# Ranking work split between the thirds of five shared expert slots, and projection weights issued two pairs ahead

### What is the reference?

```python
# layer norm, then a Mamba-2 mixer (64 heads of 64, state 128, chunk 256)
zxbcdt = layernorm(x) @ in_proj_w.T          # 2048 -> 8512 columns: z, x, B, C, dt
xBC = silu(causal_conv1d(xBC, conv_w, conv_b))
y = ssd(x, B, C, softplus(dt + dt_bias), -exp(A_log), D)
x = x + gated_rmsnorm(y, z, norm_w) @ out_proj_w.T
# layer norm, then 16 routed experts of width 768, top 4, and one shared expert
scores = sigmoid(x @ router_w.T)
_, topk_idx = top_k(scores + e_bias, 4)
topk_w = scores[topk_idx]; topk_w = topk_w / topk_w.sum()
out = sum_e combine[:, e] * (silu(g_e) * u_e @ down_e.T) + shared(x)
```

### What was edited?

GpSimd issues the loads of the first two ring reuses (tiles 6 and 7) ahead of its loop, and in loop i the loads of pair i+2 in place of pair i+1. The ring stays at six tiles, and a load still waits for the tile six earlier. In the expert stage the ordering is cut into three functions that VectorE runs at three points of slot 1; the places, one-hots, table sums and slots move to other points of slots 2 to 5, and the four table products of TensorE move from slots 2 and 3 to slots 3 and 4.

```diff
@@ pool (mixer)
+        for n in (6, 7):
+            load_w(n)
         for i in range(1, 32):
...
             for half in range(2):
-                if i + 1 < 32:
-                    load_w(2 + half + 2 * (i + 1))
+                if i + 2 < 32:
+                    load_w(2 + half + 2 * (i + 2))
@@ pe (experts)
             gate(i, 1, 0)
+            if i in (3, 4):
+                tables(2 * i - 6)
             if ahead:
                 xtrans(s, 1)
             gate(i, 1, 1)
@@
-            if i in (2, 3):
-                tables(2 * i - 4)
             if i >= 1:
                 down(i - 1)
             htrans(i, 2)
             if i == 0:
                 ranks()
-            if i in (2, 3):
-                tables(2 * i - 3)
+            if i in (3, 4):
+                tables(2 * i - 5)
@@ dve (experts); order() is cut, in this order, into order_counts(), order_streams(), order_tiles()
         for i in range(NT):
             if i == 0:
                 choose_a()
-            if i == 2:
-                places()
-                one_hot(0)
-            if i == 3:
-                take_table(1)
-                one_hot(2)
-            if i == 4:
-                take_table(3)
-                slots()
             mul(i, 0)
             if i == 0:
                 choose_b()
             if i == 1:
-                order()
+                order_counts()
+            if i == 2:
+                places()
+            if i == 5:
+                slots()
             if i >= 8:
                 choose_weight(i - 8)
             ht_ev(i, 0)
+            if i == 1:
+                order_streams()
+            if i in (3, 4):
+                take_table(2 * i - 6)
+                one_hot(2 * i - 5)
             mul(i, 1)
             ht_ev(i, 1)
+            if i == 1:
+                order_tiles()
             mul(i, 2)
             if i == 0:
                 weights()
-            if i in (2, 3):
-                take_table(2 * i - 4)
             if i >= 1:
                 y_ev(i - 1)
             ht_ev(i, 2)
-            if i in (2, 3):
-                one_hot(2 * i - 3)
+            if i == 2:
+                one_hot(0)
+            if i in (3, 4):
+                take_table(2 * i - 5)
+            if i == 3:
+                one_hot(2)
```

More of the change, by code:

```diff
@@ L1605, in weights, with order_counts @@
             vector.tensor_mul(cw[:, :, :], cw[:, :, :], _bc(ssum[:, :], 2, 16)).then_inc(s_cw, 1)
-        def order():
+        def order_counts():
             vector.wait_ge(s_rnk, 1)
@@ L1623, in order, with order_streams @@
             vector.wait_ge(s_v.h, m)
+        def order_streams():
             Tm, N23, fit, T = cut[:, 0:1], cut[:, 1:2], cut[:, 2:3], cut[:, 3:4]
@@ L1669, in order, with order_tiles @@
             vector.wait_ge(s_v.h, m)
+        def order_tiles():
             m = s_v.up(vector.tensor_tensor(
```

### Where does the old version spend its time?

One profiled execution on the slowest core, in us unless ns is written; L12 is line 12 of the kernel. 1 busy time (PEld: TensorE's weight loads), 2 busy tenths in 40 slices (PEclk: granted clock), 3 DMA queues, 4 the chain that ended last, 5 costly groups with the idle time before them and its releaser, 6 DMA issues.

```text
span 2484.9 us, 35592 instructions; the slowest of 8 cores (2449.4 to 2484.9 us)
## 1 busy us (share of the span) xinstructions
PE 2147.4 (86%) x11962; PEld 1024.3 (41%) x11962; DVE 1118.0 (45%) x2013; ACT 969.5 (39%) x1611; POOL 552.4 (22%) x557
## 2 busy tenths in 40 slices
PE   4779999999999999879987999988888886777967
PEld 2334444444444444334443444444343333333433
DVE  6478888887878888322345322211111111111211
ACT  4657877777777777200020122222121211111211
POOL 0102322222222221101001124333333321323322
PEclk9889999999999999889988999989989988888989
DMA  8999999999999997998986598999999999897983
GB/s 231 165 116 129 126 128 129 126 128 129 125 126 127 129 124 110 213 159 131 205 281 144 120 195 179 198 192 195 199 198 195 190 177 228 152 241 149 225 164 55
DMA packets 109728, 405.89 MB, mean 163 GB/s; under 512 B 34720, under 2 KB 51488, under 8 KB 92128
## 3 DMA queue, kind: packets, MB, share of 16 engines
q0 software_dynamic: 91136, 338.35, 82.9%
q1 hardware_dynamic: 18416, 65.25, 8.6%
HBM read 1015.83 MB, written 155.78 MB: 471 GB/s over the span
## 4 chain that ended last, share of the span: by engine, by line
PE 49%; DMA 37%; DVE 5%; issue 4%; another core or an unknown queue 2%; ACT 2%; POOL 1%; DVEq 0%; SPq 0%; ACTq 0%; POOLq 0%
PE pq L432 14%; DMA PD<-wdn,g_wrb 13%; PE pq L1383 13%; DMA wt<-w1p 13%; PE pS L1446 5%; PE pY L1446 5%; PE pS L1086 4%; DMA PG<-wgb,g_wrb 4%; PE pq L1086 3%; DMA PG<-wc,g_wrb 2%; DMA g_xln2f<-w2t 2%; DMA xf<-xin 2%; DMA xres<-xin 1%; PE pT L1408 1%
## 5 line engine op out<-in xcount | busy, mean ns | idle before, releaser
L432 PE MATMUL pq<-xln,wt 128*128 128x512 bf16 x3184 | 728.7, 383 | 23.6 <-DMA wt<-w1p 20.1
L1383 PE MATMUL pq<-PG,xTm 128*128 128x512 bf16 x2256 | 552.3, 394 | 87.4 <-DMA PG<-wgb,g_wrb 73.3
L432 PEld LDWEIGHTS pq<-xln,wt 128*128 128x128 bf16 x3184 | 302.2, 99 | 377.3 <-issue 56.7
L1383 PEld LDWEIGHTS pq<-PG,xTm 128*128 128x128 bf16 x2256 | 217.1, 101 | 319.8 <-issue 122.0
L821 DVE SCALAR_TENSOR_TENSOR acc<-raw,cw,acc 128x1024 f32<-128x1024 bf16 x192 | 303.4, 1580 | 21.8 <-ACT acc L644 8.1
L1446 PE MATMUL pS<-PD,hTm 128*128 128x512 bf16 x660 | 213.2, 407 | 84.6 <-DMA PD<-wdn,g_wrb 83.0
L380 POOL TENSOR_TENSOR accq<-accq,g 128x1024 f32<-128x1024 f32 x32 | 100.2, 3130 | 670.0 <-PE pq L432 532.5
L1548 DVE COPY hTm<-pT 128x256 bf16<-128x256 bf16 x165 | 47.6, 288 | 392.4 <-PE pT L1394 392.3
L1446 PE MATMUL pY<-PD,hTm 128*128 128x512 bf16 x660 | 210.5, 402 | 0.0
L1559 DVE TENSOR_SCALAR yb<-pY,wsel 128x1024 f32<-128x1024 f32 x47 | 60.3, 1284 | 326.8 <-PE pY L1446 320.6
L1494 ACT ACTIVATE sgm<-pq 128x256 bf16<-128x256 f32 x165 | 63.4, 384 | 363.9 <-PE pq L1383 363.9
(11 more groups left out here) (241 smaller groups left out, 2477.3 us busy)
## 6 DMA issues: line engine op xcount, KB each, us to landing
wc<-wga POOLq DMA_DIRECT2D x128, 512.0 KB, 46.1
wt<-w1p POOLq DMA_DIRECT2D x66, 512.0 KB, 37.8
xf<-xin SPq DMA_DIRECT2D x16, 1024.0 KB, 10.6
wc<-wsx POOLq DMA_DIRECT2D x18, 512.0 KB, 46.7
g_xln2f<-w2t POOLq DMA_DIRECT2D x8, 1024.0 KB, 36.7
xres<-xin SPq DMA_DIRECT2D x32, 256.0 KB, 9.4
w2b<-w2t POOLq DMA_DIRECT2D x8, 1024.0 KB, 38.5
out<-x2sb SPq DMA_DIRECT2D x8, 1024.0 KB, 9.4
```

What stands on the lines that cost most here:

```text
L432: mm = tensor.matmul(pq[q % 2][0:m, 0:b - a], w[:, kc, 0:m], xln[:, kc, a:b], start=(kc == 0), stop=(kc == KC - 1))
L1383: mm = tensor.matmul(pgu[(3 * i + j) % 2][:, :], src[:, kc, :], PG[P][:, j, 512 * kc:512 * kc + 512], start=(kc == 0), stop=(kc == KC - 1))
```

### How long did it take before?

| what | value |
|---|---|
| time, median of 3 (us) | 2474.26 (2472.91 to 2484.37) |
| profiled execution, its own time (us) | 2486.43 |
| its span, slowest core (us) | 2484.9 (cores 2449.4 to 2484.9) |
| PE busy | 2147.4 us, 86% |
| VectorE busy | 1118.0 us, 45% |
| DMA queue q0, share of 16 engines | 82.9% |
| weight tile wt<-w1p, issue to landing, median | 37.8 us (66 loads, 512 KB each) |
| PE waits for routed down and gate weights | 83.0 and 73.3 us |
| the chain, at 1462.16 us | 32.20 us of DMA PD<-wdn |

### What did the forecast say?

It took TensorE and the DMA queue as both nearly full in the mixer, and VectorE as holding TensorE up in the shared slots. 10 + 14 + 2 = 26 us takes 2474 to 2448 us; it took 2451, range 2434 to 2470.

### What happened to the run time?

Change in run time: -1.0%.

The changed kernel takes 0.9899 of the time before (95% interval 0.986 to 0.9939), timed on one chip. From 2474.26 us that ratio gives 2449 us; the undisturbed runs read 2449.98, 2454.23 and 2456.66 us, against 2472.39 to 2484.37 us before. Some executions of either kernel run longer, with a lower clock on one die; the times compared here are of the others, called undisturbed.

The account below looks back on a forecast made before the run.

Parts of the forecast that it names:

- 14 us of waits for VectorE: Shared slots: of TensorE's 24.6 us of waits for VectorE, 14 us go.
- 2 us of slow clock after them: Shared slots: about 2 of the 3 us of slow clock shown by the chain go with the waits.
- about 8 us of waits in slot 1: Shared slot 1: it still holds more VectorE work than fits, so about 8 of 24.6 us of waits stay.
- a few us in slots 3 and 4: Shared slots 3 and 4: a few us of residual stall are added.
- 10 of the 20.1 us of waits for weight tiles: Mixer: earlier loads remove 10 of TensorE's 20.1 us of waits for projection weights, limited by the full DMA queue.
- 3 us off for losses in the routed slots: Routed slots: part of a busier TensorE is lost to waits there, so 2451 us is taken in place of 2448.
- the gain reaches the end: Kernel end: the gain arrives there, since the first down-weight reload starts only when the last shared down product is finished.
- the prediction took about 28: Mixer: a pair of tiles is issued nearly one pair of projections earlier, about 28 us, against a median landing of 37.8 us.
- a wait that reflects the rate of the queue only moves: Mixer: with the same bytes in a full DMA queue, such waits move; 10 of the 20.1 us were counted as gain.
- The rival: Out-projection and first routed loads wait some 15 us more for DMA, VectorE late for every third: 2490 us; chance of slower 0.05.
- the later start of the gathers: Shared slots: the later slots' start should not hurt, as the gathers are first used in slot 7; no size given.

### Why the time fell as predicted, and where one term is not confirmed

The kernels were timed on three chips: the change itself on the first, parts of it on a second and a third, with the kernel before on each.

**The main cause of the gain is the shared slots**, in which TensorE (three gate/up products, or thirds, and a down product a slot) waits for VectorE less. The prediction took 16 us there: 14 us of waits for VectorE and 2 us of slow clock after them. Measured on the first chip: from the last out-projection matmul to the first routed gate the kernel before took 180.1 us and the changed one 164.6 us (means of eight cores), 15.5 us less. TensorE's waits for VectorE fell from 24.6 to 11.6 us, 13 us; the rest is less slow clock behind the stalls, where 32 matmuls had taken 8.90 and 8.38 us against 7.07 us elsewhere. In the 3.5 us behind a stall of 6.09 us the granted clock was 0.50, the lower of its two levels (1.2 GHz of 2.4), and 1.00 from 0.6 us later on; it had fallen while TensorE stood idle (a mean of 0.72 in four us of that stall). Behind the shorter stalls that are left (2.55 us) it is 0.50 as well, for about 2.5 us. With the ranking steps moved and the weight loads left as they were, the kernel took 0.9893 of the time before (0.9845 to 0.9941) on the third chip, and with both it took 0.9911 (0.9871 to 0.9952). There the ranking steps are the whole of the timed gain, within the measurement.

**Why pieces help.** TensorE's transposes wait for one multiply at a time, and each piece of ranking holds back only the multiply behind it. The last steps of the second piece, in the changed kernel's trace from the third chip (core 0, VectorE's timeline), stand like this:

```profile
1254.49 0.23 DVE L1650 TENSOR_SCALAR late<-cex,cut 128x16 f32<-128x16 f32 x1 [0.20 <-issue]
1254.64 0.23 DVE L1651 TENSOR_SCALAR gtT<-cex,cut 128x16 f32<-128x16 f32 x1
1254.77 0.23 DVE L1652 SCALAR_TENSOR_TENSOR n<-cex,cut,two 128x16 f32<-128x16 f32 x1
...
1256.27 0.18 DVE L1664 TENSOR_TENSOR pre<-pre,dA 128x16 f32<-128x16 f32 x1
1256.55 0.17 DVE L1666 TENSOR_TENSOR pre<-pre,late 128x16 f32<-128x16 f32 x1
1256.83 0.17 DVE L1668 TENSOR_TENSOR pre<-pre,dA 128x16 f32<-128x16 f32 x1
1257.11 0.23 DVE L1670 SCALAR_TENSOR_TENSOR cex<-pre,cut,cex 128x16 f32<-128x16 f32 x1
1257.51 0.42 DVE L1543 TENSOR_TENSOR hm<-sgm,pq 128x256 bf16<-128x256 bf16 x1 [0.17 <-DVE cex L1670]
```

In the lower rows each small step starts 0.28 us after the one it waits for, and the multiply (hm) stands right behind the last. So what a piece costs TensorE goes by its number of steps. The Trainium skill, in "VectorE: DVE Perf Modes", "Rules for kernel authors", advises for chained operations to reduce their count and not their semaphores. The change reduces neither, and the traces agree in that the total stays: VectorE is busy 1118.0 us with 2013 instructions before and 1117.0 us with 2013 after. No run here reduced the count. On the semaphores the trace differs for steps as small as these: the upper three rows have no wait between them and start 0.15 and 0.13 us apart, against 0.28 us with one.

**What was off inside that term.** The prediction left about 8 us of waits in slot 1 and a few us in slots 3 and 4. Measured, slot 1 keeps one wait of 3.3 us (the second piece, 24 small steps in 5.6 us, is too long for a third of 3.5 us of matmul), slot 0 keeps 1.2 us, and slots 3 and 4 keep 3.5 and 3.6 us, where the one-hots of 24 instructions stand between two multiplies. The total was nearly right (13 us went, 14 were predicted), its places were not.

**What the weight loads gave is not confirmed.** The prediction counted 10 of the 20.1 us of waits for weight tiles, took 3 us off for losses in the routed slots, and let the rest reach the end. At the end of the mixer they brought twice that on the first chip (985.2 to 965.3 us), since waits fell from a mean of 16.8 to 4.6 us a core and fewer matmuls ran after a stall. On the third chip, where the kernel before had waited for weight tiles for only 3.0 us a core, they ended the mixer 4.8 us earlier and brought next to nothing at the end of the kernel: the mean span of a core was 2404.9 us with them and 2405.3 us without them, ranking steps moved in both. So the step "the gain reaches the end" held there for the shared slots and not for the mixer, but the mixer had little to give.

On the first chip, where the waits were long, both parts of the change were never apart, and their shares are not measured. The out-projection behind the mixer took 6.8 us longer there, and on every core it now waited 2.8 to 7.8 us for its first weights, at most 2.4 us before; 13.1 of the 19.9 us were left behind it. The timed gain of about 25 us leaves some 9 us beside the 15.5 us of the shared slots. That would fit the 7 us that the prediction let through, but no run shows that it is the loads'. On the second chip the loads alone ended the mixer 8.1 us earlier than the ranking steps alone, and the out-projection took 255.7 us behind the one and 255.8 us behind the other (means of six cores each), so the out-projection does not always take the gain back. The undisturbed times of those kernels are too few to show what reached the end.

**What the loads did do.** GpSimd's timeline in the kernel before, first chip, core 0: a loop in 27.0 and 26.6 us (the prediction took about 28).

```profile
409.18 0.59 POOL L366 DMA_DIRECT2D wt<-w1p  x1
...
436.17 0.59 POOL L366 DMA_DIRECT2D wt<-w1p  x1
...
462.76 0.59 POOL L366 DMA_DIRECT2D wt<-w1p  x1
```

In the changed kernel, core 0: 25.7 us a loop, each load for the pair after the one loaded at this point before.

```profile
409.71 0.59 POOL L366 DMA_DIRECT2D wt<-w1p  x1 [1.15 <-PE pq L434]
...
435.41 0.59 POOL L366 DMA_DIRECT2D wt<-w1p  x1 [1.15 <-PE pq L434]
...
461.11 0.59 POOL L366 DMA_DIRECT2D wt<-w1p  x1 [1.15 <-PE pq L434]
```

The time from issue to landing of a weight tile on core 0, in the stretches 150 to 350, 350 to 550, 550 to 750 and 750 to 960 us. Before:

```profile
DMA to landing us min/median/max: 25.9/34.5/44.8
DMA to landing us min/median/max: 33.7/41.5/50.0
DMA to landing us min/median/max: 34.8/42.4/50.4
DMA to landing us min/median/max: 33.8/38.1/50.0
```

After:

```profile
DMA to landing us min/median/max: 24.4/30.7/37.4
DMA to landing us min/median/max: 32.7/40.7/48.1
DMA to landing us min/median/max: 43.7/52.3/59.9
DMA to landing us min/median/max: 56.6/63.2/69.9
```

Before, the landing stops growing at about 42 us, where TensorE begins to wait: the loop runs at the queue's rate. After, TensorE runs at its own rate and the queue falls ever further behind, by some 10 to 12 us in 200, until the mixer is over. The reserve is one more pair of tiles, and it is spent and not renewed. With half of the expert weights' copies left out (share of the DMA engines 0.61 in place of 1.01) tiles landed in 11.7 us on a core, the old order had no wait for them on any core, and the mixer ended at 957.2 us, with the new order 957.9 us. The prediction had the reason, "a wait that reflects the rate of the queue only moves", but counted half of the 20.1 us as waits that go for good; with half of the copies left out all of them went. The Trainium skill, in "DMA: Bandwidth & Descriptors", "Anatomy of one DMA — SWDGE (gpsimd) path", says that DMA engines do not wait on semaphores but only consume their queues, and that a wait happens on the issuing engine before. The traces agree as far as they show it: the wait for the ring stands in GpSimd's rows (1.15 us above), and a load issued about a loop earlier joined a longer line.

**The rival.** The way to a slower kernel was 15 us more of waits in the out-projection and VectorE late for every third. The first half happened in part on the first chip: the out-projection took 6.8 us longer, and the waits for the experts' gate and down weights grew from a mean of 171.7 to 175.4 us a core. The second did not: slot 2 takes 15.9 us, as an undisturbed slot. Nor did the later start of the gathers hurt, as predicted: on core 1 the changed kernel transposes the first gathered tokens from 1389.70 us on, in slot 7, without a wait.

**The time.** 2451 us was predicted and the ratio gives 2449 us. Of the sum one term, 16 us for the shared slots, was measured at 15.5. The other, 10 us for the loads less 3 for losses later, was 0.4 us on the one chip where it could be told apart, and is unknown on the first. So that the total came within 2 us is in part luck, as far as these runs show. What makes up the rest, some 9 us on the slowest core of the first chip and 4 us on that of the third, stays open; on the third chip the kernel with the ranking steps alone has routed slots 8.5 us shorter than before, in single traces that differ by more than that from core to core.

### What carries over to other kernels?

Cut side work on a helper engine into pieces no longer than the slack between two hand-overs to the busy engine, and look at where each piece stands; in this kernel the total stayed as it was and half of the waits went. Before a load is issued earlier, look at its time to landing through the stage: if it is flat and the queue is full, more lead buys a reserve that is spent once; here leaving bytes out of the queue took away all of the waits with the old lead. Follow such a gain to the last instruction, with the other half of the change taken away, before it is counted.

### What did the runs show of the hardware that was not expected?

The rate at which the DMA engines served the same instructions differed between chips or executions: with the old order of loads the waits for weight tiles were 16.8 us a core on the first chip, 3.5 us (ranking steps moved) on the second and 3.0 us on the third (six cores with an even clock); in the changed kernel the landing on core 0 at the mixer's end was 63.2 us on the first and 41.0 us on the third. The third chip also ran the kernel before faster, 2445.37 us at the median against about 2474 us on the first. A term that hangs on a full queue is therefore worth a different number on each chip, while TensorE's waits for VectorE, with the ranking steps at their old places, were 24.3 to 27.0 us on every core of all three.
